# Attention outputs and scores of a slot moved behind the offset convolution and the deform matmul on TensorE

## What was changed

On PE, `x_first` is called after the offset convolution, the turned columns, the sum and the deform matmul of the slot, right ahead of `x_rest`, and no longer right behind the turned samples. Nothing else is changed, and in slots without attention the order is as it was.

```diff
@@ body, on TensorE @@
                             bi, bt, p = pair_of(di, t, q)
                             if bi is not None:
                                 turn_samples(bi, bt, p, hb[n % 2])
-                        if xi is not None:
-                            x_first(xi, n)
                         if fi is not None and q == OM:
                             offsets(fi, ft, 2)
                         if gi is not None and q >= Q - 2:
...
                         if pi is not None and q in (WD, WD + 1):
                             deform(pi, pt_, q - WD)
                         if xi is not None:
+                            x_first(xi, n)
                             x_rest(xi, n)
```

## The computation

```python
# layer 0
x = x + _dwconv(x, pos_w, pos_b)
qkv = _ln(x) @ qkv_w + qkv_b                    # 49 windows of 8x8 pixels
_, idx = jax.lax.top_k(logits, 4)               # each window picks 4 windows by their means
att = softmax(einsum('bpqhd,bpkhd->bphqk', q_pix * SCALE, k_sel))
o = einsum('bphqk,bpkhd->bpqhd', att, v_sel)
xh = xh + (o + _dwconv5x5(v)) @ wo_w + wo_b
xh = xh + gelu(_ln(xh) @ mlp_w1 + mlp_b1) @ mlp_w2 + mlp_b2
# layer 1
offset_feat = relu(conv1x1(concat([feat_arm(xh), feat_up * 2.0]), w_off))
om = conv3x3(offset_feat, w_offmask) + b_offmask    # offsets and masks, 8 groups x 9 taps
val = bilinear samples of feat_up at the offset places, times sigmoid(mask)
out = relu(einsum('bgckhw,ogck->bohw', val, w_dcn) + b_dcn) + xh
```

## Baseline

| | before |
|---|---|
| time, median of 3 runs (lowest to highest) | 12588.55 us (12582.88 to 12598.67) |
| the profiled execution: time / span | 12578.14 us / 12576.3 us |
| PE busy (matmuls) | 10447.2 us, 83% of the span |
| ACT busy | 9056.2 us, 72% |
| DVE busy | 7811.8 us, 62% |
| GpSimd busy | 6684.0 us, 53% |
| chain of waits that ended last | PE 45%, DVE 12%, issue 11%, ACT 10%, DVE's queue 8%, the rest below 6% each |

### Profiler output for the unedited kernel

One profiled execution on the slowest core, in us unless ns is written; L12 is line 12 of the kernel. 1 busy time (PEld: TensorE's weight loads), 2 busy tenths in 40 slices (PEclk: granted clock), 3 DMA queues, 4 the chain that ended last, 5 costly groups with the idle time before them and its releaser, 6 DMA issues.

```text
span 12576.3 us, 500764 instructions
## 1 busy us (share of the span) xinstructions
PE 10447.2 (83%) x187900; PEld 7892.3 (63%) x187900; DVE 7811.8 (62%) x11602; ACT 9056.2 (72%) x19604; POOL 6684.0 (53%) x6048
## 2 busy tenths in 40 slices
PE   3678888888888888888888888888888888882888
PEld 2346666666666666666666666666666666661677
DVE  6456657566666756666675666667566666751754
ACT  1357777777777777777777777777777777772778
POOL 0025555656555564655556465555646555566577
PEclk8789999999999999999999999999999999996998
DMA  4235555545555555555555555555455455551454
GB/s 135 57 87 123 127 124 126 125 122 124 125 125 125 127 122 126 124 124 126 126 124 124 128 124 125 128 125 126 119 127 125 122 126 124 124 124 41 121 134 122
DMA packets 1841852, 1512.11 MB, mean 120 GB/s; under 512 B 1004384, under 2 KB 1377376, under 8 KB 1836960
## 3 DMA queue, kind: packets, MB, share of 16 engines
q1 hardware_dynamic: 1834468, 1474.31, 47.5%
q0 software_dynamic: 4608, 2.37, 0.1%
HBM read 1297.68 MB, written 178.25 MB: 117 GB/s over the span
## 4 chain that ended last, share of the span: by engine, by line
PE 45%; DVE 12%; issue 11%; ACT 10%; DVEq 8%; SPq 5%; POOLq 3%; DMA 2%; POOL 2%; ACTq 1%
PE windows L1041 10%; PE bank_small L998 7%; PE bank_small L1055 5%; DVE bank_post L1550 5%; DVEq L1549 5%; PE windows L1015 4%; PE bank_post L969 3%; DVE prod L1606 3%; PE bank_scores L915 3%; ACT hats L1258 2%; DVEq L1535 2%; PE bank_scores L924 2%; ACT hats L1262 2%; PE bank_post L965 2%; SPq L535 1%
## 5 line engine op out<-in xcount | busy, mean ns | idle before, releaser
L1606 DVE TENSOR_TENSOR prod<-windows,wy 128x640 f32<-128x640 f32 x4032 | 3292.3, 820 | 2796.5 <-PE windows L1015 2037.1
L695 POOL TENSOR_TENSOR prod<-prod 128x768 f32<-128x768 f32 x1344 | 2464.8, 1834 | 4027.3 <-DVE prod L1606 4025.7
L1041 PEld LDWEIGHTS windows<-fx,hats 64*64 64x64 f32 x129024 | 2647.1, 138 | 1410.6 <-issue 1306.4
L1041 PE MATMUL windows<-fx,hats 64*64 64x80 f32 x129024 | 3307.3, 242 | 184.9 <-issue 65.8
L1258 ACT ACTIVATE hats<-hats,cst 128x512 f32<-128x512 f32 x4032 | 2875.3, 713 | 326.3 <-DMA hats<-sample_columns 274.0
L1262 ACT ACTIVATE hats<-hats 128x512 f32<-128x512 f32 x4032 | 2509.2, 622 | 0.5
L1550 DVE SCALAR_TENSOR_TENSOR bank_post<-xpad,lepw,bank_post 128x448 f32<-128x448 f32 x2688 | 1850.0, 688 | 222.5 <-issue 1.3
L998 PE MATMUL bank_small<-wom,ofp 128*128 128x216 f32 x8064 | 1752.9, 354 | 60.6 <-ACT rt L1311 59.9
L697 POOL TENSOR_TENSOR prod<-prod 128x384 f32<-128x384 f32 x1344 | 1485.8, 1106 | 192.9 <-issue 1.6
L700 POOL TENSOR_TENSOR val<-prod 128x384 f32<-128x384 f32 x1344 | 1440.8, 1072 | 268.6 <-issue 229.2
L998 PEld LDWEIGHTS bank_small<-wom,ofp 128*128 128x128 f32 x8064 | 1434.7, 194 | 116.6 <-issue 77.9
(11 more groups left out here) (196 smaller groups left out, 12166.0 us busy)
## 6 DMA issues: line engine op xcount, KB each, us to landing
hats<-sample_columns SPq DMA_DIRECT2D x2688, 336.0 KB
ksel<-k_windows SPq DMA_DIRECT2D x3136, 32.0 KB
vsel<-v_windows SPq DMA_DIRECT2D x3136, 32.0 KB
fx<-map_columns SPq DMA_DIRECT2D x64, 420.0 KB
xpad<-in_x SPq DMA_DIRECT2D x17, 1568.0 KB, 11.5
q_windows<-qb SPq DMA_DIRECT2D x112, 224.0 KB, 3.4
k_windows<-kb SPq DMA_DIRECT2D x112, 224.0 KB, 3.9
v_windows<-vb SPq DMA_DIRECT2D x112, 224.0 KB, 3.2
```

The costliest lines, as they stand in the source:

```text
L695: pool.tensor_tensor(v[:, :, 0:n], v[:, :, 0:n], v[:, :, n:2 * n], ALU.add)
L1041: last[h] = pe.matmul(o[m], hat[:, m], fx[XP * h:XP * h + XP, g, row:row + WR, :].rearrange("p r c -> p (r c)"), start=True, stop=True)
L1606: dve.tensor_tensor(o, x, w.unsqueeze(3).to_broadcast([128, 2, CP * WR, CG]), ALU.mult).then_inc(s_wm, 1)
```

## Measured

Slower: a run takes 1.1% more time than it did.

| | before | after |
|---|---|---|
| median of 4 runs (lowest to highest) | 12585.72 us (12562.21 to 12598.67) | 12734.83 us (12699.41 to 12742.63) |
| ratio, 95% interval | | 1.0112 (1.0092 to 1.0131) |
| span of the profiled execution | 12576.3 us | 12740.8 us |
| PE busy, from the page | 10447.2 us | 10592.0 us |
| span less PE busy | 2129.1 us | 2148.8 us |

The account below looks back on a forecast made before the run. The prediction let time move only through TensorE's waiting gaps and other engines' input times, following slots being TensorE-bound. 36 us gained, 18 us lost and some loss from later scores came close to nothing: 12585 us, range 12520 to 12660.

Parts of the forecast that it names:

- a gap of TensorE there lies off the path: Slot 5, deform matmul first: some 90 us longer standing, little on the path setting the end; a fifth, 18 us, lost.
- The size of the stop: Slot 5: TensorE stands about 0.7 to 0.8 us longer, some 90 us at 122 slots where scores already waited for VectorE.
- The turned columns: Slot 2: columns come a scores group earlier, which can take most of 72.7 us of waiting off ScalarE.
- the outputs' wait: Nearly always slot 3: outputs wait 244.8 us for ScalarE's copy; the sum run inside it gives back 45 us at most.
- the gain of 36 us: All attention slots: a fifth of at most 178 us of waits (45 + 60 + 73) given back.
- The ReLU that was to come sooner: Slot 6: deform matmul no longer behind outputs of about 0.8 us, so the offset convolution's 59.9 us wait shrinks.
- Late scores: Attention slots: scores 1.3 us later still meet the maximum in time; some loss from them, no size given.
- The strongest way to the other side: Slot 5's longer stop holds back following slots, bound by TensorE: 12660 us; chance of slower 0.28.

## Looking back

### Why the prediction was wrong

The forecast was 12585 us, within 12520 to 12660, most likely no change; the kernel took 12734.83 us, 1.1% more.

- **Main cause.** With the deform matmul first in slot 5 (the slots are the nine steps of a tile, 0 to 8), TensorE stops for a flag that VectorE writes behind its weighing (105.5 us in all, 2.2 us before). With the flag written ahead of the weighing and all else as changed, the kernel took 12598.0 us against 12588.98 us before; with only slot 5 put back to the old order it took 12587.91 us. With the stop gone or shortened there is no loss. By itself the stop costs about half of the loss; the other half appears only where the turned columns of slot 2 also come sooner.
- **The step that failed: that a gap of TensorE there lies off the path, so that only a fifth of it, 18 us, would be lost.** Where the stop was there without more frequent half clock, about two thirds of it were lost: with the new order in slot 5 alone the kernel took 71.1 us more and waited 108.7 us for the flag, with the new order everywhere but in slot 2 it took 67.5 us more and waited 101.8 us. In the full change the loss, 146 to 149 us, is longer than the wait itself, and there the matmuls run slower, more often at half clock (1.2 of 2.4 GHz): they took 144.8 us more for the same records, the idle time of TensorE grew by only 19.7 us, and the mean granted clock (the share of full speed that TensorE got) fell from 0.926 to 0.907. No term of the sum stood for the clock. The same stretch of slots took 18.29 us at full clock in one image and 20.68 us at 0.83 in another; VectorE, which the forecast took to run without a gap, was idle for 1.4 us of the first and 2.9 us of the second.
- **The size of the stop was not the fault.** About 90 us of longer standing were forecast, 0.7 to 0.8 us at each of the 122 places where the scores had waited for VectorE. Only 61 of those lie in slot 5, with 30.5 us; the rest are in slots 2 and 8. Measured were 98 stops in slot 5 with 105.5 us, where the waits for the flag and for VectorE had been 32.7 us, so 73 us came on top.
- **The turned columns (a small transposition that ScalarE waits for) were counted as a gain when they come sooner, and they made the stop dearer.** ScalarE's wait for them fell as forecast (72.7 to 13.3 us), and the outputs' wait fell by 88.4 us, where 45 us at most were forecast. But the gain of 36 us did not come: with only slot 5 in the old order the time is that of before (12587.91 us). In a tile compared in both traces, TensorE's wait had moved from slot 3 (1.21 to 0.87 us) to slot 4 (1.41 to 1.74 us), and half clock became more frequent: in the six tiles per image where the loss lies, 90 stretches in all, it was met in 30 before and in 60 with the new order in all slots but slot 5. With the stop and the old order in slot 2, 26 of 90 met it, and the kernel took 12658.94 us; with the stop and the early columns, 76 of 90, and 12734.83 us. So a little under half of the loss of 146 to 149 us is the stop without more frequent half clock (67 to 71 us), and the rest appears only when both are there.
- **The ReLU that was to come sooner** did not shorten the offset convolution's wait: 59.9 us before, 70.0 us after.
- **Late scores were rightly held harmless in the main.** The forecast's 36 us of gain and 18 us of loss leave some 14 us that it gives to later scores without working them out. VectorE's wait for scores rose from 136.2 to 285.3 us, yet with the flag early it is still 255.8 us and the time is that of before.
- **The strongest way to the other side** was named as this stop, at 12660 us. With the new order in slot 5 alone the kernel took 12662.54 us. The forecast's figure had no sum behind it, so that it comes so near is luck. That the stop would meet the shifted wait of slot 4 was not seen.

The Trainium skill, on the page "TensorE: Matmul & The Clock Gate", section "HAM oscillation — how this bites in real kernels", tells of a kernel whose waits send the array back to half clock every time around the loop; here it came back in most rounds, 76 of 90 like stretches, but not in all. The section of the Trainium skill puts the extra time at the throttled time times one half. Twice the missing clock share times the span is the time at half clock, 1861 us before (2 x 0.074 x 12576.3) and 2370 us after (2 x 0.093 x 12740.8), so an estimate by that page of the Trainium skill is some 254 us more; the matmuls took 144.8 us more, and that measurement decides.

What stays open: the half clock was never taken away by itself. Eight small matmuls put ahead of the stop took 2.00 us where the stop was about 1 us, 77 of 90 stretches still met half clock, and the kernel took 12880.01 us. That the clock carries most of the second half is argued from the busy time of TensorE and from stretches of the same work at both clocks, and the counts of half clock come from one profiled execution of each kernel.

### What to carry to other kernels

Before an instruction is moved ahead of others on an in-order queue, look at the semaphores it waits for: the instruction that it overtakes may have covered that wait, and here the whole loss hung on a flag of 0.14 us written behind a 0.8 us instruction. A short stop of TensorE in a stretch that already has waits is not priced by its length; read the granted clock and the duration of equal matmuls on both sides of it. And when a change gives an engine its input sooner but what comes next is bound elsewhere, the wait only moves: ask what it moves next to.

### What the runs showed of the hardware

TensorE fell to half clock (1.2 GHz) in this loop though none of the waits ahead of it was long. In one tile of the changed kernel it waited 0.87 us in slot 3 and 1.74 us in slot 4, with matmuls between, and it ran at half clock before the stop of 0.76 us began; the same ten records of the deform matmul behind the stop took 2.48 us there and 1.28 us before. Of the 76 stretches (slots 3 to 8 of a tile, 90 counted) of the changed kernel that met half clock, 67 met it before slot 5's wait for the flag. With the stop the half clock covered more of a stretch: the granted clock of the stretches that met it was 0.84 to 0.86 in the four kernels with the stop and 0.90 to 0.91 in the three without or with it shortened. It is not settled by the order alone: of 15 equal stretches at one position (slot 185 of the image's 252) 6 met half clock and 9 did not, and the stop of 1.30 us in an image at full clock was longer than the 1.05 us in an image at half clock. Small matmuls did not keep the clock up: of 60 stretches with eight of them put ahead of the stop 54 met half clock, 49 without them, and in 25 of the 54 the clock fell while they ran.
